# A vision transformer on one core: two of four MLP tiles normalised by ScalarE, a set function table, and a final norm spread over three engines

**Profile.** One profiled execution on the slowest core, in us unless ns is written; L12 is line 12 of the kernel. 1 busy time (PEld: TensorE's weight loads), 2 busy tenths in 40 slices (PEclk: granted clock), 3 DMA queues, 4 the chain that ended last, 5 costly groups with the idle time before them and its releaser, 6 DMA issues.

```text
span 7024.3 us, 209837 instructions
## 1 busy us (share of the span) xinstructions
PE 6493.5 (92%) x61738; PEld 5234.2 (75%) x61739; DVE 5600.3 (80%) x18137; ACT 4444.2 (63%) x8934; POOL 2415.7 (34%) x2127
## 2 busy tenths in 40 slices
PE   8899999998999999899999989999999059999779
PEld 8877777776777777677777767777777048888667
DVE  1388888787888888788888778888888878888643
ACT  2277777666777775577777657777766025555433
POOL 0122222263222216422222452222236754444530
PEclk9899999999999999999999989999999579999755
DMA  7744444204444430244444014444420000000002
GB/s 252 222 130 129 129 130 131 67 0 115 130 130 130 130 108 2 71 130 131 130 128 130 26 30 130 129 129 129 131 65 0 13 0 0 0 0 0 1 21 53
DMA packets 559857, 616.60 MB, mean 88 GB/s; under 512 B 84705, under 2 KB 509889, under 8 KB 559745
## 3 DMA queue, kind: packets, MB, share of 16 engines
q1 hardware_dynamic: 559746, 615.27, 30.7%
HBM read 394.28 MB, written 220.60 MB: 88 GB/s over the span
## 4 chain that ended last, share of the span: by engine, by line
PE 86%; DVE 4%; ACT 4%; issue 3%; POOL 1%; DMA 1%; DVEq 0%; SPq 0%; ACTq 0%; POOLq 0%
PE ps L1421 13%; PE ps L1396 13%; PE ps L1436 12%; PE ps L1573 5%; PE ps L1329 4%; PE ps L1462 3%; PE ps L1582 3%; PE ps L1477 3%; PE ps L1368 3%; PE ps L1361 3%; PE ps L1363 3%; PE ps L1797 2%; ACT U L1211 2%; PE ps L1720 2%; PE ps L1625 2%
## 5 line engine op out<-in xcount | busy, mean ns | idle before, releaser
L1136 ACT ACTIVATE U<-ps 99x396 f32<-99x396 f32 x4096 | 1996.7, 501 | 743.4 <-PE ps L1421 693.5
L701 DVE TENSOR_REDUCE mx<-ps 99x2 f32<-99x394 f32 x4096 | 2206.8, 563 | 237.9 <-PE ps L1396 207.4
L483 POOL TENSOR_TENSOR rstd<-ve,half 99x4 f32<-99x4 f32 x704 | 721.9, 1025 | 3418.7 <-DVE ve L672 2761.0
L1396 PE MATMUL ps<-QK 96*99 96x198 f32 x8192 | 1574.9, 284 | 12.7 <-DMA QK<-parts_d 8.6
L1421 PE MATMUL ps<-QK 112*99 112x198 f32 x8192 | 1573.3, 284 | 5.5 <-ACT QK L1126 3.7
L1396 PEld LDWEIGHTS ps<-QK 96*99 96x99 f32 x8192 | 1057.6, 167 | 336.9 <-issue 210.5
L1421 PEld LDWEIGHTS ps<-QK 112*99 112x99 f32 x8192 | 1040.3, 166 | 286.4 <-issue 125.5
L1436 PE MATMUL ps<-U 99*32 99x198 f32 (+1 forms) x16384 | 954.1, 338 | 0.5
L1436 PEld LDWEIGHTS ps<-U 99*32 99x32 f32 (+1 forms) x16384 | 390.9, 109 | 217.0 <-ACT U L1136 2.0
L1582 PE MATMUL ps<-w,U 128*99 128x128 f32 x4096 | 489.4, 273 | 0.0
L1573 PE MATMUL ps<-yT,w 128*128 128x396 f32 x1024 | 403.8, 518 | 58.3 <-ACT yT L1203 58.3
(11 more groups left out here) (177 smaller groups left out, 11436.0 us busy)
## 6 DMA issues: line engine op xcount, KB each, us to landing
parts_d<-parts SPq DMA_DIRECT2D x256, 792.0 KB, 3.3
QK<-parts_d SPq DMA_DIRECT2D x1536, 99.0 KB, 2.2
QK<-parts_d SPq DMA_DIRECT2D x3072, 49.5 KB, 2.1
U<-in_patches SPq DMA_DIRECT2D x128, 588.0 KB, 4.5
out_h<-H SPq DMA_DIRECT2D x128, 96.0 KB, 1.7
w<-in_fc_w SPq DMA_DIRECT2D x8, 128.0 KB
wqkv<-in_qkv_w SPq DMA_DIRECT2D x4, 192.0 KB
wc<-in_conv_w SPq DMA_DIRECT2D x1, 384.0 KB
```

What stands on the lines that cost most here:

```text
L483: nc.gpsimd.tensor_tensor(rstd[:, b, :], ve[:, b, :], half[:, :], ALU.pow).then_inc(s_pw, 1)
L701: nc.vector.reduce_max(mx[:, qt, 2 * t:2 * t + 2], bank(S_BANK + u % 2, TT, W2).rearrange("p (e m) -> p e m", e=2)[:, :, 0:VT], AX.X).then ...
L1136: nc.scalar.activation(PT[:, v, :], bank(T_BANK + v % 2, TT, W2), ACT.Exp, scale=SCALE).then_inc(probs_ready, 1)
L1396: last = nc.tensor.matmul(ps[0:TT, S_BANK + u % 2, e * NT:(e + 1) * NT], QK[0:96, b, t, 0, jj * NT + qt * TT:jj * NT + (qt + 1) * TT], QK[ ...
```

**Old kernel.**

| what | us |
|---|---|
| device time, median of 3 (lowest to highest) | 7024.15 (7022.03 to 7025.29) |
| profiled execution, time / span | 7026.1 / 7024.3 |
| PE busy / VectorE busy / ScalarE busy / GpSimd busy | 6493.5 / 5600.3 / 4444.2 / 2415.7 |
| MLP stage of layer 1, 220 us from 1360: PE / VectorE / ScalarE / GpSimd busy | 208.04 / 184.66 / 136.90 / 133.62 |
| normalising of one pair on VectorE, first tile to last | 1.11 |

**Reference program.**

```python
def layernorm(x, w, b):
    mu = jnp.mean(x, axis=-1, keepdims=True)
    var = jnp.mean(jnp.square(x - mu), axis=-1, keepdims=True)
    return (x - mu) * jax.lax.rsqrt(var + EPS) * w + b
for i in range(DEPTH):            # DEPTH = 4
    ...                           # attention: h = h + (o @ proj_w[i] + proj_b[i])
    y = layernorm(h, ln2_w[i], ln2_b[i])
    y = jax.nn.gelu(y @ fc1_w[i] + fc1_b[i], approximate=False)
    h = h + (y @ fc2_w[i] + fc2_b[i])
return layernorm(h, norm_w, norm_b)
```

**Change tried.** ScalarE calls GELU once on a one-element tile ahead of each layer's MLP loop and Exp once behind it. In the MLP, VectorE normalises tiles 0 and 1 as before and computes -mean times rstd for tiles 2 and 3, which ScalarE normalises (`norm_rest`). TensorE, GpSimd and VectorE wait for both halves. In the final norm ScalarE normalises all four tiles, GpSimd and VectorE do the weight and the bias of a pair in one instruction each, and one step of the loop works on statistics, mean and variance, shift, and bias of different pairs. Counters and small tiles for this are declared (`mlp_shift`, `mlp_normed_act`, `fin_shift`; left out below).

```diff
@@ -49,10 +49,14 @@
         bnst = sb("bnst", [TT, 2, 4, 6])
         mv = sb("mv", [TT, 2, 4, 2])
         ve = sb("ve", [TT, 2, 4])
+        spare3 = sb("spare3", [1, 2])
         rstd = sb("rstd", [TT, 2, 4])
+        fshift = sb("fshift", [TT, 2, 4])
+        shift = sb("shift", [TT, 2, 2])
         half = sb("half", [TT, 4])
         spare = sb("spare", [1, 1])
         spare2 = sb("spare2", [1, 1])
+        table = sb("table", [1, 1])
 
 
         tower = ExitStack()
...
@@ -470,6 +477,7 @@
                 pool.sem_inc(each, START)
             pool.sem_inc(parts_out, PARTS0)
             nc.gpsimd.memset(half[:, :], -0.5)
+            nc.gpsimd.memset(table[:, :], 0.0)
             nc.gpsimd.memset(QK[:, :, :, :, :].bitcast(f32), 0.0)
             nc.gpsimd.memset(M2[:, :, :], 0.0).then_inc(init_done, 1)
 
@@ -481,6 +489,10 @@
                 pool.wait_ge(s_ve, START + gp + 1)
                 pool.wait_ge(s_z, START + gp - 1)
                 nc.gpsimd.tensor_tensor(rstd[:, b, :], ve[:, b, :], half[:, :], ALU.pow).then_inc(s_pw, 1)
+
+            def inv_std_mlp(gp, b):
+                pool.wait_ge(mlp_normed_act, START + gp - 1)
+                inv_std(gp, b, mlp_var_eps, mlp_normed, mlp_rstd)
 
             def add_row(gp, p, s_z, row, s_out):
 
@@ -516,14 +528,16 @@
 
 
                 pool.wait_ge(wb_in, 48 * L + 48)
-                inv_std(g0, 0, mlp_var_eps, mlp_normed, mlp_rstd)
+                inv_std_mlp(g0, 0)
                 with pool.Fori(0, NPAIR // 2 - 1) as r:
                     for b in (0, 1):
                         p = 2 * r + b
-                        inv_std(g0 + p + 1, 1 - b, mlp_var_eps, mlp_normed, mlp_rstd)
+                        inv_std_mlp(g0 + p + 1, 1 - b)
+                        pool.wait_ge(mlp_normed_act, START + g0 + p + 1)
                         add_row(g0 + p, p, mlp_normed, fbrow, mlp_bias_in)
-                inv_std(g0 + NPAIR - 1, 1, mlp_var_eps, mlp_normed, mlp_rstd)
+                inv_std_mlp(g0 + NPAIR - 1, 1)
                 for p in (NPAIR - 2, NPAIR - 1):
+                    pool.wait_ge(mlp_normed_act, START + g0 + p + 1)
                     add_row(g0 + p, p, mlp_normed, fbrow, mlp_bias_in)
 
             pool.wait_ge(tower_added, START + 1 + LAYERS * NPAIR)
@@ -537,18 +551,22 @@
 
             def last_weight(p, b):
                 pool.wait_ge(fin_normed, START + p + 1)
-                for i in range(2):
-                    two = x1e[:, b, 2 * i:2 * i + 2, 0:DIM]
-                    last = nc.gpsimd.tensor_tensor(two, two, wnorm[:, :, :], ALU.mult)
-                last.then_inc(fin_weighted, 1)
-            inv_std(0, 0, fin_var_eps, fin_normed, fin_rstd)
-            with pool.Fori(0, NPAIR // 2 - 1) as r:
-                for b in (0, 1):
-                    inv_std(2 * r + b + 1, 1 - b, fin_var_eps, fin_normed, fin_rstd)
-                    last_weight(2 * r + b, b)
-            inv_std(NPAIR - 1, 1, fin_var_eps, fin_normed, fin_rstd)
-            last_weight(NPAIR - 2, 0)
-            last_weight(NPAIR - 1, 1)
+                four = x1e[:, b, :, 0:DIM].rearrange("p (i t) d -> p i t d", i=2)
+                nc.gpsimd.tensor_tensor(four, four, wnorm[:, :, :].unsqueeze(1).to_broadcast([TT, 2, 2, DIM]),
+                                        ALU.mult).then_inc(fin_weighted, 1)
+
+            def last_step(p, b, ok):
+                if ok(1):
+                    last_weight(p + 1, 1 - b)
+                if ok(3):
+                    inv_std(p + 3, 1 - b, fin_var_eps, fin_normed, fin_rstd)
+            for p in range(-3, 1):
+                last_step(p, p % 2, lambda k: p + k >= 0)
+            with pool.Fori(0, NPAIR // 2 - 2) as r:
+                for b in (1, 0):
+                    last_step(2 * r + 2 - b, b, lambda k: True)
+            last_step(NPAIR - 3, 1, lambda k: k < 3)
+            last_step(NPAIR - 2, 0, lambda k: k < 2)
 
 
             def slice_step(p, b, A=True):
@@ -814,6 +832,21 @@
                 dve.wait_ge(att_added, START + g0 * 2 + IMGS)
                 dve.wait_ge(wb_in, 48 * L + 48)
 
+                def normed_half(gp, p, b):
+
+                    dve.wait_ge(mlp_rstd, START + gp + 1)
+                    dve.wait_ge(mlp_normed_act, START + gp - 1)
+                    nc.vector.scalar_tensor_tensor(out=shift[:, b, :], in0=mv[:, b, 2:4, 0], scalar=-1.0, in1=rstd[:, b, 2:4],
+                                                   op0=ALU.mult, op1=ALU.mult).then_inc(mlp_shift, 1)
+                    dve.wait_ge(mlp_normedT, START + gp)
+                    for t in (0, 1):
+                        last = nc.vector.tensor_scalar(z[:, t, :], H[:, ds(p * 4 + t, 1), :].rearrange("p a d -> p (a d)"),
+                                                       mv[:, b, t, 0:1], rstd[:, b, t:t + 1], ALU.subtract, ALU.mult)
+                    last.then_inc(mlp_normed, 1)
+
+                def stats_mlp(gp, p, b):
+                    stats(gp, p, b, mlp_stats, mlp_meanvar, mlp_var_eps, mlp_rstd, mlp_normed)
+
                 def resid(gp, p, b):
                     dve.wait_ge(mlp_out, START + gp + 1)
                     dve.wait_ge(mlp_bias_in, START + gp + 1)
@@ -822,16 +855,16 @@
 
                 def step(p, b, more_stats=True, more_norm=True, back=True):
                     if more_stats:
-                        stats(g0 + p + 3, p + 3, 1 - b, mlp_stats, mlp_meanvar, mlp_var_eps, mlp_rstd, mlp_normed)
+                        stats_mlp(g0 + p + 3, p + 3, 1 - b)
                     if more_norm:
-                        normed(g0 + p + 2, p + 2, b, mlp_rstd, mlp_normed, mlp_normedT)
+                        normed_half(g0 + p + 2, p + 2, b)
                     if back:
                         resid(g0 + p - 1, p - 1, 1 - b)
-                stats(g0, 0, 0, mlp_stats, mlp_meanvar, mlp_var_eps, mlp_rstd, mlp_normed)
-                stats(g0 + 1, 1, 1, mlp_stats, mlp_meanvar, mlp_var_eps, mlp_rstd, mlp_normed)
-                normed(g0, 0, 0, mlp_rstd, mlp_normed, mlp_normedT)
-                stats(g0 + 2, 2, 0, mlp_stats, mlp_meanvar, mlp_var_eps, mlp_rstd, mlp_normed)
-                normed(g0 + 1, 1, 1, mlp_rstd, mlp_normed, mlp_normedT)
+                stats_mlp(g0, 0, 0)
+                stats_mlp(g0 + 1, 1, 1)
+                normed_half(g0, 0, 0)
+                stats_mlp(g0 + 2, 2, 0)
+                normed_half(g0 + 1, 1, 1)
                 step(0, 0, back=False)
                 with dve.Fori(0, NPAIR // 2 - 2) as r:
                     step(2 * r + 1, 1)
@@ -849,32 +882,56 @@
                 dve.wait_ge(s_pw, START + p + 1)
                 normalise(dst, p, b).then_inc(s_z, 1)
 
-            def last_norm(p, b):
-
-                dve.wait_ge(fin_done, START + p - 1)
-                norm_out(p, b, x1e[:, b], fin_rstd, fin_normed)
+            def last_stats(p, b):
+                for t in range(4):
+                    last = nc.vector.bn_stats(bnst[:, b, t, :], H[:, ds(p * 4 + t, 1), :].rearrange("p a d -> p (a d)"))
+                last.then_inc(fin_stats, 1)
+
+            def last_meanvar(p, b):
+                dve.wait_ge(fin_stats, START + p + 1)
+                dve.wait_ge(fin_shift, START + p - 1)
+                nc.vector.memset(spare3[:, b:b + 1], 0.0)
+                for t in range(4):
+                    last = nc.vector.bn_aggr(mv[:, b, t, :], bnst[:, b, t, :])
+                last.then_inc(fin_meanvar, 1)
+
+            def last_eps(p, b):
+                dve.wait_ge(fin_meanvar, START + p + 1)
+                dve.wait_ge(fin_rstd, START + p - 1)
+                nc.vector.tensor_scalar(ve[:, b, :], mv[:, b, :, 1], EPS, None, ALU.add).then_inc(fin_var_eps, 1)
+
+            def last_shift(p, b):
+                dve.wait_ge(fin_rstd, START + p + 1)
+                dve.wait_ge(fin_normed, START + p - 1)
+                nc.vector.scalar_tensor_tensor(out=fshift[:, b, :], in0=mv[:, b, :, 0], scalar=-1.0, in1=rstd[:, b, :],
+                                               op0=ALU.mult, op1=ALU.mult).then_inc(fin_shift, 1)
 
             def last_bias(p, b):
                 dve.wait_ge(fin_weighted, START + p + 1)
-                for i in range(2):
-                    last = nc.vector.tensor_tensor(H[:, ds(p * 4 + 2 * i, 2), :], x1e[:, b, 2 * i:2 * i + 2, 0:DIM],
-                                                   bnorm[:, :, :], ALU.add)
-                last.then_inc(fin_done, 1)
-
-            def fin_stats_of(p, b):
-                stats(p, p, b, fin_stats, fin_meanvar, fin_var_eps, fin_rstd, fin_normed)
-            fin_stats_of(0, 0)
-            fin_stats_of(1, 1)
-            last_norm(0, 0)
-            with dve.Fori(0, NPAIR // 2 - 1) as r:
+                nc.vector.tensor_tensor(H[:, ds(p * 4, 4), :].rearrange("p (i t) d -> p i t d", i=2),
+                                        x1e[:, b, :, 0:DIM].rearrange("p (i t) d -> p i t d", i=2),
+                                        bnorm[:, :, :].unsqueeze(1).to_broadcast([TT, 2, 2, DIM]),
```

(64 more changed lines are left out.)

**Forecast.** It took TensorE, delayed by a table load, to bound the MLP stage, and put all of the final norm on the path. 7024 less 77 (MLP), 35 (final norm) and 4 (layer boundaries) gave 6908 us, range 6872 to 6952.

**After the run.** The kernel now needs 1.6% less time.

The kernel took 6906.63 us (median of 4 runs, 6904.66 to 6913.05) against 7023.55 us before (7022.03 to 7025.29): ratio 0.9835, 95% interval 0.9818 to 0.9852. The span of the profiled execution fell from 7024.3 to 6902.9 us, by 121.4 us (the medians differ by 116.9).

| stretch | before | after | gained |
|---|---|---|---|
| start of the span to the first bias instruction of the final norm (holds all four MLP stages) | 5482.4 | 5394.5 | 87.9 |
| first to last bias instruction of the final norm | 201.1 | 163.9 | 37.2 |
| from there to the end | 1340.8 | 1344.5 | -3.7 |

A forecast was written before the change was run, and what follows sets the result against it.

The forecast's parts named there:

- The load sets the pace of every other pair: MLP loop: a GELU call ahead takes the table load out; 0.5 to 0.7 us an iteration, 124 times, about 77 us.
- the borders of the stages: Layer boundaries: a few table loads there may give 4 us more.
- Two tiles for ScalarE: MLP: two normalising tiles, about 0.97 us a pair, fit ScalarE's idle time and relieve VectorE; both halves reach 3.4 to 3.5 us.
- The final norm: Final norm: normalising moved to ScalarE brings a pair from 3.19 to 2.65 us; 64 times 0.54, or 35 us.
- a loop through ScalarE, GpSimd and VectorE: Final norm: the loop norm, weight, bias, shift, norm spans two pairs and is near 5 us.
- ScalarE's four tiles: Final norm: ScalarE needs 1.9 us to normalise the four tiles of a pair.
- VectorE was put at about 2.4 us a pair: Final norm: moving 1.11 us of normalising to ScalarE brings VectorE to about 2.4 us a pair.
- GpSimd was put at a little under 2.7 us a pair: Final norm: GpSimd has 2.7 us a pair, a little less with one wide multiply.
- The strongest case for slower: MLP load stays, no gain there; final norm turns serial at about 4.0 us a pair; some 7075 us; slower: 0.03.

**Why the prediction came out close, and where its steps were off.**

Forecast were 6908 us, 116 us off the time before; measured were 6906.63 us, 117 us off. The main cause of the gain is a table load of ScalarE (ACT_TABLE_LOAD in the traces, 1.28 us, one in each iteration of the MLP loop ahead of a GELU) that no longer stands in the loop. With nothing but the two one-element calls (GELU ahead of each layer's MLP loop, Exp behind it) added, the kernel before took 6941.57 us, 85 us less than without them (7027.08 us beside it), and with these calls alone taken out of the changed kernel it took 6990.60 us, 84 us more than with them. The rest is the final norm, 37 us from its first bias instruction to its last. These parts add up to 117 us only within the 4 us by which the time of the kernel before differed from one set of runs to the other (7023.55 and 7027.08 us).

**The load sets the pace of every other pair: right, a little small.** The step was that TensorE paces the MLP loop, that the 1.28 us load makes yT, the input of the first matmul (fc1), late, and that a call ahead of the loop takes the load out. It did: the loads went from 124 to 8, TensorE from 170.11 to 180.00 us busy in 180 us, and a loop iteration from 7.52 to 6.85 us. That is 0.67 us an iteration, or 83 us, where the middle of 0.5 to 0.7 us, or 77 us, had been put: the half that never had a load went from 3.52 to 3.42 us too, as its fc1, the one right behind the wait, took 1.59 us and now takes 1.50. For the borders of the stages 4 us had been forecast. In the changed kernel's trace 5 us are left for them, but the last addition of the MLP stages, at 5371.9 us there, came at 5372.7 to 5374.7 us in the traces of three variants with the same MLP stages, so this figure is good to some 3 us.

On ScalarE's table the Trainium skill, "ScalarE: Activation LUTs", section "What ACT_TABLE_LOAD costs", states about 1283 ns for the load itself and about 2.66 us for a switch with its drain. The 1283 ns are what each of the 124 loads lasted here; no drain shows with one. In the loop before the change the GELU began 0.01 us after the load's end (1507.80 and 1507.79 us). In the changed kernel a load stood right between two activations, and the second began 1.30 us after the first had ended (1343.55 and 1342.25 us), so a switch took 1.30 us there and not 2.66. Of the load's 1.28 us the loop lost 0.67.

**Two tiles for ScalarE: right that they fit in, wrong as a part of the gain.** The step had ScalarE's relief of VectorE and the removed load bring both halves to TensorE's pace together. The load alone does it. With the load back but two tiles still on ScalarE, two pairs took 7.52 us, the same as before the change; with the load gone and all four tiles on VectorE they took 6.84 us. VectorE had 14 of 180 us to spare even then. In the MLP loop the move of tiles is worth nothing that the runs show; the step that gave it a part of the gain is one that failed.

**The final norm: the sum held, by two errors against each other.** The step put a pair at 2.65 us, from a loop through ScalarE, GpSimd and VectorE of near 5 us for two pairs. Measured were 2.60 us a pair, 37 us gained where 35 had been put (for 64 steps, where first to last instruction are 63, which is worth half a microsecond). That the work given to ScalarE is needed for it was right: with the new order kept and normalising put back on VectorE a pair took 3.30 us against 3.19 us before, and the kernel 6952.41 us. But the terms were put too long. ScalarE's four tiles were put at 1.9 us and took 1.65. VectorE was put at about 2.4 us a pair, which its own figures do not give: VectorE was busy for 190.3 of 200 us, so 3.0 of the 3.19 us of a pair, and less the 1.11 us moved to ScalarE that is 1.9 us, or 2.1 with the shift. GpSimd was put at a little under 2.7 us a pair and needed 2.2, as its weight multiply fell to 1.17 us from about 1.76 us for two. And a stall was not foreseen: the shift stood for about 0.9 us in every other pair while GpSimd multiplied. With mean and variance in PSUM, and nothing else changed, the stall was gone, two pairs took 4.39 us where near 5 had been put, and the kernel 6883.35 us; VectorE was then busy for 2.0 us a pair (119.91 of 130 us). So the estimate hit the total of a loop that, without the stall, would have been 0.4 us a pair faster, and that was luck.

**What went against it.** The strongest case for slower, that the load stays and the final norm becomes one serial loop of 4.0 us a pair, did not come: neither half of it happened. In the profiled pair the MLP stages and the final norm gained 125 us, 9 more than forecast. From the last bias to the end the changed kernel took 3.7 us more, in stages that the change does not touch. The slice stage there, from its first yT activation to its last, took 841.6 us before, 846.1 us with the whole change, and 841.8 to 844.6 us in the five traces of kernels with parts of it or a variant, with the same work; why stays open. The medians of the times lie 117 us apart where the profiled pair lies 121 apart, so the closeness of the whole sum is in part luck too.

**What to carry to other kernels.**

Look for a table load inside a loop: if entry and back edge hold different functions, one throwaway call ahead of the loop can move it out, and what that is worth is the time that it costs the bounding engine (0.67 us of 1.28 here), not its length. In the embedding loop 32 loads of the same 1283 ns stand in both kernels and cost nothing that the trace shows: after the change TensorE began its next group of convolution matmuls every 2.21 us, with a load in between (252.93 and 255.14 us, load at 252.97) and without one (255.14 and 257.35). When two changes act on one stage, try each alone, since only one of them may carry the gain. Where a tiny VectorE instruction lasts a microsecond, look whether it ends together with a GpSimd instruction. Reading one of its inputs from PSUM took the wait away here.

**What the runs showed of the hardware.**

A VectorE instruction on 99 by 4 numbers with two inputs in SBUF, 0.12 to 0.16 us alone, took 1.06 us when GpSimd was already multiplying two SBUF tiles, and ended with it (5427.88 and 5427.86 us). The same instruction with one input in PSUM took 0.15 us under the same multiply. The Trainium skill, "SBUF — State Buffer", section "Summary: rules for kernel authors", states that where a VectorE instruction has two SBUF inputs while a GpSimd one reads SBUF, the second to issue is blocked until the first finishes; the trace agrees in these two numbers.

It did not need two tiles: with the shift split into four instructions of one column each, the addition of EPS to 99 by 4 numbers, one tile from SBUF to SBUF, waited in its place (0.67 instead of 0.17 us), while the four did not (173 to 214 ns each, in all pairs). The same page of the Trainium skill, section "Who interferes with whom", names tensor_scalar, which the addition is, among the operations that can take the shared ports; the trace agrees for this one. Nor did every GpSimd instruction hold VectorE up. In the changed kernel the bias, with two SBUF inputs, took its usual 0.69 us under GpSimd's power, which reads SBUF too and ran from 5425.72 to 5426.73 us:

```profile
5425.72 1.01 POOL L491 TENSOR_TENSOR rstd<-ve,half 99x4 f32<-99x4 f32 x1
5425.91 0.69 DVE L911 TENSOR_TENSOR H<-x1e,bnorm 99x512 f32 x1 [0.47 <-POOL x1e L555]
```

For this pair of instructions the rule just quoted, that the second waits for the end of the first, did not hold.

The other way round it costs GpSimd. Before the change one of its weight multiplies of 99 by 256 lasted up to 1174 ns and another 627, as the source line shows; in the changed kernel all 64 wide ones, of twice the size, lasted 1172 to 1176 ns:

```profile
L542 POOL TENSOR_TENSOR x1e<-x1e,wnorm x128: 627/681/1174, 5479.7 to 5682.5; 99x256 f32<-99x256 f32 x128
```

The multiply of the changed kernel in the same view:

```profile
L555 POOL TENSOR_TENSOR x1e<-x1e,wnorm x64: 1172/1174/1176, 5393.2 to 5557.2; 99x512 f32<-99x512 f32 x64
```

Before the change VectorE's bias had begun ahead of the first multiply of a pair (5546.85 and 5547.01 us). With normalising back on VectorE in the changed kernel, a wide multiply that began 0.31 us before the end of a bias (5429.30 and 5429.61 us) took 1.35 us. That the bias held these multiplies up is read from the traces alone and was not tried by itself.
